# Convolving K and V over two PSUM banks at once, with split softplus buffers, grouped ScalarE functions, narrower weight loads and a new loop order

**Profile.** One profiled execution on the slowest core, in us unless ns is written; L12 is line 12 of the kernel. 1 busy time (PEld: TensorE's weight loads), 2 busy tenths in 40 slices (PEclk: granted clock), 3 DMA queues, 4 the chain that ended last, 5 costly groups with the idle time before them and its releaser, 6 DMA issues.

```text
span 1106.8 us, 20427 instructions; the slowest of 8 cores (1075.1 to 1106.8 us)
## 1 busy us (share of the span) xinstructions
PE 968.4 (87%) x6572; PEld 856.7 (77%) x6572; DVE 784.5 (71%) x1916; ACT 596.4 (54%) x1335; POOL 727.2 (66%) x997
## 2 busy tenths in 40 slices
PE   6377898989999999898899999999999979777995
PEld 3266787969797988786888888888887969666884
DVE  4567484948696979695868787869696955423898
ACT  2656474765675757574666666766566731112331
POOL 3277666776878787776777878777878776212341
PEclk9586798998999999999999999999999999765998
DMA  4001404020202030404020303021202020510100
GB/s 133 26 20 27 58 23 63 23 67 23 68 23 68 23 68 22 68 22 68 23 68 21 70 21 70 22 68 23 68 23 49 23 49 23 162 43 1 58 30 20
DMA packets 128745, 50.50 MB, mean 46 GB/s; under 512 B 69760, under 2 KB 124032, under 8 KB 128640
## 3 DMA queue, kind: packets, MB, share of 16 engines
q1 hardware_dynamic: 128640, 49.20, 19.3%
HBM read 37.06 MB, written 12.12 MB: 44 GB/s over the span
## 4 chain that ended last, share of the span: by engine, by line
PE 44%; DVE 26%; DMA 12%; issue 8%; ACT 7%; SPq 1%; POOL 1%; DVEq 0%; POOLq 0%; ACTq 0%
PE a L1490 14%; PE ch L1490 8%; DMA wh<-in_heads 7%; PE tiF L1490 5%; PE tiL L1490 5%; PE lvF L1490 4%; DVE pre L1007 4%; PE lvL L1490 4%; DMA scr_T<-bT 2%; DVE tiF L1163 2%; DVE pre L1005 2%; DVE whh L964 2%; DVE tiF L1171 2%; DVE tiL L1175 1%; DVE bY L1166 1%
## 5 line engine op out<-in xcount | busy, mean ns | idle before, releaser
L602 POOL TENSOR_TENSOR NTK<-NTK,PB 128x256 f32<-128x256 f32 x192 | 129.5, 674 | 95.9 <-issue 55.2
L1007 DVE SCALAR_TENSOR_TENSOR pre<-a,const,pre 128x511 f32<-128x511 f32 (+2 forms) x240 | 176.9, 737 | 2.5 <-ACT pre L715 2.4
L1490 PE MATMUL lvF<-FF,NTK 128*128 128x128 f32 x896 | 129.8, 290 | 10.4 <-DVE AT L1088 5.7
L1490 PEld LDWEIGHTS lvF<-FF,NTK 128*128 128x128 f32 x896 | 115.3, 200 | 17.6 <-POOL FF L605 10.7
L1088 DVE COPY_PREDICATED AT<-mask,lvF 128x256 f32<-128x256 uint32 x112 | 58.2, 520 | 96.5 <-PE lvF L1490 95.9
L1490 PE MATMUL lvL<-FL,NTK 128*128 128x64 f32 x896 | 116.4, 273 | 4.5 <-DVE NTK L1074 3.4
L1490 PEld LDWEIGHTS lvL<-FL,NTK 128*128 128x128 f32 x896 | 114.1, 196 | 7.7 <-issue 4.7
L605 POOL TENSOR_TENSOR FF<-FF,PB 128x512 f32<-128x512 f32 x96 | 108.8, 1134 | 0.0
L834 ACT COPY U<-ch 128x128 f32<-128x128 f32 x128 | 34.0, 266 | 120.0 <-PE ch L1490 119.0
L715 ACT ACTIVATE pre<-a,const 128x512 f32<-128x512 f32 x80 | 55.5, 694 | 70.4 <-PE a L1490 69.8
L1490 PE MATMUL a<-xh,whh 128*128 128x512 f32 x192 | 80.6, 420 | 12.5 <-DVE pre L1007 9.9
(11 more groups left out here) (329 smaller groups left out, 2807.1 us busy)
## 6 DMA issues: line engine op xcount, KB each, us to landing
wh<-in_heads SPq DMA_DIRECT2D x16, 512.0 KB, 7.5
scr_A<-NTK SPq DMA_DIRECT2D x32, 256.0 KB, 2.7
TM<-scr_T SPq DMA_DIRECT2D x16, 512.0 KB, 4.2
TT<-scr_TT SPq DMA_DIRECT2D x16, 512.0 KB, 5.5
fsp<-in_experts SPq DMA_DIRECT2D x6, 384.0 KB, 3.4
ow<-in_o_w SPq DMA_DIRECT2D x16, 128.0 KB, 3.0
wh<-in_experts SPq DMA_DIRECT2D x3, 384.0 KB, 4.2
R<-in_xT SPq DMA_DIRECT2D x2, 512.0 KB, 6.0
```

Of the source, the lines that this page charges most:

```text
L602: nc.gpsimd.tensor_tensor(kl, kl, bcast(pl[:, :, 1:2], [P, C * HALF // n, n]), ALU.mult)
L1007: nc.vector.scalar_tensor_tensor(dst[:, back:], src[:, 0:TH - back], w, dst[:, back:], ALU.mult, ALU.add).then_inc(conv_done if end else c ...
L1490: return nc.tensor.matmul(o, l, r, start=start, stop=stop)
```

**Old kernel.**

| | before |
|---|---|
| median of 3 runs | 1109.89 us (1105.56 to 1115.6) |
| profiled execution, span of the slowest core | 1106.8 us |
| PE (TensorE matmul) busy | 968.4 us, 87% |
| PEld (weight load) busy | 856.7 us, 77% |
| DVE (VectorE) busy | 784.5 us, 71% |
| ACT (ScalarE) busy | 596.4 us, 54% |
| POOL (GpSimd) busy | 727.2 us, 66% |
| chain that ended last | PE 44%, DVE 26%, DMA 12%, issue 8%, ACT 7% |
| granted TensorE clock, mean by core | 0.923 to 0.944 of full speed |

**Computes.**

```python
def _short_conv(x, w):            # 4 taps along the tokens, then SiLU
    xp = jnp.pad(x, ((0, 0), (K - 1, 0), (0, 0)))
    y = sum((xp[:, i:i + T, :] * w[:, i] for i in range(K)))
    return jax.nn.silu(y)

def step(S, inp):                 # scan over the tokens, for each head
    q_t, k_t, v_t, g_t, b_t = inp
    S = S * jnp.exp(g_t)[..., None]
    err = v_t - jnp.einsum('bhk,bhkv->bhv', k_t, S)
    S = S + b_t[..., None, None] * (k_t[..., None] * err[..., None, :])
    o_t = jnp.einsum('bhk,bhkv->bhv', q_t, S)
    return (S, o_t)

q, k, v = (_short_conv(hidden_states @ w, conv_w) for each of q, k, v)
gk = -jnp.exp(A_log)[:, None] * jax.nn.softplus(hidden_states @ f_w1 @ f_w2 + dt_bias)
beta = jax.nn.sigmoid(hidden_states @ b_w)
q, k = _l2norm(q) * Dk ** (-0.5), _l2norm(k)
o = _kda_scan(q, k, v, gk, beta)
o = o * jax.lax.rsqrt(jnp.mean(o * o, axis=-1, keepdims=True) + EPS_NORM) * o_norm_w
o = (o * jax.nn.sigmoid(gate)).reshape(B, T, H * Dv) @ o_w

x = _layernorm(x + attention(x))
x = _layernorm(x + moe(x))        # shapes: x (4, 1024, 256), H 16, Dk = Dv = 128
```

**Modification.** K and V are each projected for both halves into one PSUM tensor of two banks, A12, and convolved there as one row of 1024 tokens; Q is convolved last, over 512 tokens, with the last four L tokens in front of it in the other bank. The separate halo operations and the buffer for the three kept columns are gone, and pre is one buffer of 1024 instead of two of 512. The softplus buffer fsp exists once for each half. The input for the residual is loaded straight into acc. From level 4 on, the left operand of the level products (KR) is loaded with 112, 96 or 66 columns instead of 128, and the last tt_ product loads 66 instead of 64. Each engine's list of pieces is reordered, ScalarE's so that equal functions stand closer together.

```diff
+WIDER = 2
+WIDE = HALF + WIDER
-KL, QF, KF, VL, VF = range(5)
-CONVS = {KL: ("k", L), QF: ("q", F), KF: ("k", F), VL: ("v", L), VF: ("v", F)}
+CK, CV, CQ = range(3)
+CONVS = {CK: "k", CV: "v", CQ: "q"}
 NCONV = len(CONVS)
+KL, KF, QF = range(3)
-        pre = sb("pre", [P, 2, TH])
-        tail = sb("tail", [P, 3, HALO])
+        pre = sb("pre", [P, HALVES * TH])
-        fsp = sb("fsp", [P, 4, TH])
+        fsp = sb("fsp", [P, HALVES, 4, TH])
+        A12 = ps("a12", HALVES)
+        A = [ps("a0"), A12[:, 0:TH], A12[:, TH:]]
+        TURNED_BANK = {KL: 1, KF: 2, QF: 1}
+        TURNED = len(TURNED_BANK)
+        qtail_ps = A[1][:, TH - TAPS:]
+        def left_rows(l):
+
+            return max(P - (1 << l), WIDE) if l >= LOW else P
...
-            def keep_tail(n, x):
-
-
-                wait(act, conv_done, cv(n - 1, VF))
-                if x == QF:
-                    act.wait_ge(qtail_mm, n + 1)
-                    nc.scalar.copy(tail[:, 0], qtail_ps[:, TAPS - HALO:]).then_inc(tail_q, 1)
-                else:
-                    act.wait_ge(proj_done, cv(n, x))
-                    nc.scalar.copy(tail[:, 1 if x == KL else 2], A[BANK[x]][:, TH - HALO:])
-
-            @of_head(0)
             def tap(n, x):
 
                 act.wait_ge(proj_done, cv(n, x))
 
-                wait(act, silu_done, cv(n, x) - 2)
-                w = convw[:, "qkv".index(CONVS[x][0]), n, HALO:TAPS]
-                nc.scalar.activation(pre[:, cv(n, x) % 2], A[BANK[x]][:], ACT.Copy, scale=w).then_inc(tap_done, 1)
+                wait(act, silu_done, cv(n, x) - 1)
+                src, dst = (A[2], pre[:, 0:TH]) if x == CQ else (A12[:], pre[:])
+                w = convw[:, "qkv".index(CONVS[x]), n, HALO:TAPS]
+                nc.scalar.activation(dst, src, ACT.Copy, scale=w).then_inc(tap_done, 1)
...
+                scale_ow(p)
+                square_o(o)
                 f_start(n, L)
+                copy_x(4, p, L)
+                copy_x(4, p, F)
                 f_e(n, L)
+                tap(n, CK)
                 take_first(h)
-                scale_ow(p)
-                copy_x(4, p, L)
-                keep_tail(n, KL)
-                tap(n, KL)
-                keep_tail(n, QF)
-                tap(n, QF)
-                square_o(o)
-                copy_x(4, p, F)
+                copy_x(5, p, L)
+                f_start(n, F)
+                f_e(n, F)
                 f_l(n, L)
-                silu(n, KL)
-                copy_x(5, p, L)
-                tap(n, KF)
-                silu(n, QF)
-                f_start(n, F)
+                copy_x(5, p, F)
+                copy_x(6, p, L)
+                f_l(n, F)
+                silu(n, CK)
+                init_kr(n, L)
+                copy_u(p, 0)
+                tap(n, CV)
+                f_d(n, L)
+                gate(n)
+                copy_u(p, 1)
+                f_d(n, F)
+                copy_x(6, p, F)
+                raise_blocks(h)
+                init_kr(n, F)
+                copy_u(p, 2)
+                silu(n, CV)
+                tap(n, CQ)
+                copy_u(p, 3)
+                copy_u(p, 4)
+                silu(n, CQ)
                 squares(n, KL)
-                f_e(n, F)
-                copy_x(6, p, L)
-                init_kr(n, L)
-                f_d(n, L)
+                squares(n, KF)
+                copy_u(p, 5)
+                lower_t(h)
+                squares(n, QF)
+                copy_u(p, 6)
+                copy_u(p, 7)
+                copy_krt(h, F)
+                copy_krt(h, L)
                 if n == 0:
                     betas()
-                copy_x(5, p, F)
-                copy_u(p, 0)
-                keep_tail(n, VL)
-                tap(n, VL)
-                f_l(n, F)
-                silu(n, KF)
-                tap(n, VF)
-                copy_u(p, 1)
-                copy_x(6, p, F)
-                raise_blocks(h)
-                copy_u(p, 2)
-                f_d(n, F)
-                copy_u(p, 3)
-                squares(n, QF)
-                copy_u(p, 4)
-                silu(n, VL)
-                lower_t(h)
-                copy_u(p, 5)
-                init_kr(n, F)
-                squares(n, KF)
-                copy_u(p, 6)
-                copy_krt(h, L)
-                silu(n, VF)
-                gate(n)
-                copy_u(p, 7)
-                copy_krt(h, F)
...
-            def conv(n, x, backs=range(1, TAPS)):
-
-                name, s = CONVS[x]
-                src, dst = A[BANK[x]], pre[:, cv(n, x) % 2]
-                at = "qkv".index(name)
-                if 1 in backs:
+            def conv(n, x, back):
+
+                if back == 1:
                     dve.wait_ge(tap_done, cv(n, x))
-                for back in backs:
-                    t = HALO - back
-                    w = convw[:, at, n, t:t + 1]
-                    if back > 1:
-                        dve.wait_ge(conv_step, (HALO - 1) * (cv(n, x) - 1) + back - 1)
-                    end = back == HALO
-                    if s == F:
-                        if back > 1:
-                            dve.wait_ge(halo_step, HALO * (3 * n + (QF, KF, VF).index(x)) + back - 1)
-                        nc.vector.scalar_tensor_tensor(dst[:, 0:back], tail[:, at, HALO - back:], w, dst[:, 0:back],
-                                                       ALU.mult, ALU.add).then_inc(halo_step, 1)
-                    nc.vector.scalar_tensor_tensor(dst[:, back:], src[:, 0:TH - back], w, dst[:, back:], ALU.mult, ALU.add
-                                                   ).then_inc(conv_done if end else conv_step, 1)
+                else:
+                    dve.wait_ge(conv_step, (HALO - 1) * (cv(n, x) - 1) + back - 1)
+                w = convw[:, "qkv".index(CONVS[x]), n, HALO - back:TAPS - back]
+                if x == CQ:
+                    src, dst = A12[:, TH - back:HALVES * TH - back], pre[:, 0:TH]
+                else:
+                    src, dst = A12[:, 0:HALVES * TH - back], pre[:, back:]
+                nc.vector.scalar_tensor_tensor(dst, src, w, dst, ALU.mult, ALU.add).then_inc(conv_done if back == HALO else conv_step, 1)
...
             def proj(n, x):
-                name, s = CONVS[x]
-                if x == KL:
+                if x == CK:
 
                     wait(pe, r_init, half(n - 1, F))
-                elif x == QF:
-                    pe.wait_ge(tail_q, n + 1)
-                else:
-
-                    pe.wait_ge(conv_done, cv(n, x - 2))
-                    if x == VL:
-
-                        pe.wait_ge(sq_done, TURNED * n + TURN[KL] + 1)
-                at = {"q": WQ, "k": WK, "v": WV}[name]
-                with_x(A[BANK[x]][:], n, at, s).then_inc(proj_done, 1)
-
-            @of_head(0)
-            def proj_qtail(n):
-
-                wait(pe, r_init, half(n - 1, L))
-                with_x(qtail_ps, n, WQ, L, slice(TH - TAPS, TH)).then_inc(qtail_mm, 1)
+                else:
+                    pe.wait_ge(conv_done, cv(n, x) - 1)
+                at = {"q": WQ, "k": WK, "v": WV}[CONVS[x]]
+                if x == CQ:
+                    with_x(qtail_ps, n, at, L, slice(TH - TAPS, TH))
+                else:
+                    with_x(A[1], n, at, L)
+                with_x(A[2], n, at, F).then_inc(proj_done, 1)
...
+                rows = left_rows(l)
                 for b in range(C):
-                    ins = mm(LV[s][:, b * x * HALF:(b + 1) * x * HALF], KR[:, h % 2, s, b], right[:, :, b])
+                    ins = mm(LV[s][0:rows, b * x * HALF:(b + 1) * x * HALF], KR[:, h % 2, s, b, 0:rows], right[:, :, b])
                 ins.then_inc(lvl_mm[s], 1)
...
-                        ins = mm(narrow(TI[s])[0:HALF, b], XL[:, s, b], right[:, b])
+                        ins = mm(narrow(TI[s])[0:WIDE, b], XLW[:, s, b * HALF:b * HALF + WIDE], right[:, b])
...
             for h in range(-1, H):
                 n, p, o = h + 1, h - 1, h - 2
+                if n == 0:
+                    betas()
+                level(0, h, F)
                 proj_f(n, L)
                 level(0, h, L)
                 x_(4, p, L)
-                proj(n, KL)
-                proj_qtail(n)
-                level(0, h, F)
+                x_(4, p, F)
                 t_(4, p, L)
-                proj(n, QF)
-                if n == 0:
-                    betas()
                 level(1, h, F)
-                x_(4, p, F)
+                proj(n, CK)
                 tt_(4, p, L)
-                level(1, h, L)
-                proj_f(n, F)
                 t_(4, p, F)
-                level(2, h, F)
                 x_(5, p, L)
                 tt_(4, p, F)
-                proj(n, KF)
+                level(2, h, F)
+                t_(5, p, L)
+                proj_f(n, F)
+                x_(5, p, F)
+                tt_(5, p, L)
+                level(1, h, L)
+                x_(6, p, L)
+                level(3, h, F)
                 level(2, h, L)
```

(116 more changed lines are left out.)

162 lines of the change are left out of this document (69 added, 93 removed).

**Effect.** The edit cost 0.91% of the run time.

| | before | after |
|---|---|---|
| median of 11 runs each | 1109.49 us | 1122.66 us |
| ratio to before | 1 | 1.0091, 95% interval 1.0060 to 1.0122 |
| profiled execution, span of the slowest core | 1106.8 us | 1111.9 us |
| VectorE / ScalarE busy | 784.5 / 596.4 us | 782.7 / 519.1 us |
| granted TensorE clock, by core | 0.923 to 0.944 | 0.903 to 0.917 |

What follows compares the result with a forecast made beforehand. No single engine was taken as the wall, TensorE busy for 94.7 of 100 us; 1 us from narrower loads plus 1 from shorter waits a head over 17 rounds gives 1110 - 34 = 1076 us, range 1038 to 1112.

Steps and rivals of the forecast that it cites:

- forecast gain: Head loop: 2 us a head reach the end, over 17 rounds 34 us, more in stretches like that at 500 us.
- narrower weight loads: TensorE, 24 load instructions of each half at 112, 96 and 66 columns: 0.8 us a head saved, counted as 1.
- shorter waits: TensorE in the head loop: waits for the other engines shrink, 1 us a head reaching the end.
- VectorE's saving: Convolutions: 14.9 us a head become at most 11.1, at least 3.8 us less, most of it off the path.
- ScalarE's saving: Table loads of a head: about five instead of eight, some 3.8 us less, most of it off the path.
- strongest counter-argument: K, V, Q share one bank pair, Q's Silu last: 1.5 us a head more, 1135 us; chance of slower 0.14.

**Why the prediction was wrong.**

**The main cause.** The change made the kernel 0.9% slower (ratio 1.0091, interval 1.0060 to 1.0122) because its new order leaves TensorE sparse in the second half of each round, and its granted clock then falls to 1.2 GHz for a while in most rounds: 4.58 us a round against 0.85 before, and rounds of 56.07 us against 54.98. That is shown by one run: with nine useless multiplies a round put into the sparse places, TensorE had 2 us more work, the half-clock time fell to 0.31 us a round, and the kernel ran at 0.9887 (0.9850 to 0.9925) of the time before, 2.0% faster than the changed one. With two pieces of TensorE's own work moved into the sparse places and nothing added, the half-clock time fell to 1.01 us and the ratio to 1.0038 (1.0006 to 1.0070). A line through the changed kernel's 88 rounds gives 0.41 us for each us at half clock. By this estimate the 3.7 us more than before cost 1.5 us a round, more than the whole loss of 1.1; the filled kernel's rounds are in fact 1.5 us shorter.

**What is left without the clock.** The prediction forecast 2 us less a round, 34 us in all. With the clock restored by the useless multiplies a round took 54.60 us, 0.4 us less than before. So the clock explains why the kernel became slower, and not why the forecast gain is missing: its two terms, 1 us from narrower weight loads and 1 us from shorter waits, failed on their own, as told below.

**The Trainium skill on this.** "TensorE: Matmul & The Clock Gate", section "What's actually happening", says that "the default state is throttled, and activity releases the throttle". This case's traces agree: in one round the clock falls at the end of and behind the stretch where TensorE was busy for 7.18 of 10 us, and it stays at 1.00 in the same part of a round once that is filled to 8.66 us.

**VectorE's saving: the size was right, its worth was not.** The prediction said at least 3.8 us a head less on the convolutions; it was 5.0 us, (237.9 - 157.7) / 16. It called most of this off the path. With 4.0 us a round given back to VectorE by useless operations that read the same PSUM banks, the kernel took 1.0442 of the time before, with rounds 2.3 us longer. So the saving did matter, and without it the new order is some 4% slower than the old one. What spends it is the new order as a whole: Q's sums come last, and the chain of the state (u, s, y) stands with less other work of TensorE between its links. Which of these counts most was not separated; the bank pair and the order were not undone one without the other.

**Part of VectorE's saving never came.** VectorE's busy time stayed at 784.5 and 782.7 us although the convolutions fell by 80 us. Operations that the change did not touch became slower: in the whole span, the three small sums and one small copy before,

```profile
L1140 DVE COPY bY<-bM 64x8 f32<-64x8 f32 x16 | 3.0, 187 | 0.6
...
L1025 DVE TENSOR_SCALAR ssum<-sqs 128x8 f32<-128x8 f32 x16 | 2.7, 166 | 0.0
L1026 DVE TENSOR_SCALAR ssum<-sqs 128x4 f32<-128x4 f32 x16 | 2.6, 165 | 0.0
L1024 DVE TENSOR_SCALAR nsum<-sqs 128x8 f32<-128x8 f32 x16 | 2.6, 163 | 4.3 <-ACT sq L748 4.3
```

and after:

```profile
L1119 DVE COPY bY<-bM 64x8 f32<-64x8 f32 x16 | 21.1, 1321 | 0.6
...
L1004 DVE TENSOR_SCALAR ssum<-sqs 128x8 f32<-128x8 f32 x16 | 15.0, 936 | 0.0
L1003 DVE TENSOR_SCALAR nsum<-sqs 128x8 f32<-128x8 f32 x16 | 14.1, 884 | 4.4 <-ACT sq L741 4.4
...
L1005 DVE TENSOR_SCALAR ssum<-sqs 128x4 f32<-128x4 f32 x16 | 10.8, 672 | 0.0
```

These are 50 us more, and the subtraction of the softplus adds 10 (24.1 to 33.9). The rest of the missing 78 us, 18 us, is spread over other operations and was not traced. The timeline of core 7 shows what stands beside them, VectorE and then GpSimd:

```profile
490.38 1.23 DVE L1005 TENSOR_SCALAR ssum<-sqs 128x4 f32<-128x4 f32 x1
```

```profile
490.32 1.27 POOL L573 TENSOR_TENSOR FF<-kd,dd 128x512 f32<-128x512 f32 x1
```

An operation on four columns starts while GpSimd multiplies 512 and ends with it, at 491.6 us. Before the change GpSimd had come to the end of its work ahead of these very sums and waited for them (18.7 us in 15 rounds on the slowest core, 0.3 us after), so they were short. "SBUF — State Buffer" of the Trainium skill, section "Who interferes with whom", has the rule that a VectorE copy or tensor_scalar in its two-port mode and a GpSimd operation block each other, and that the later one waits to the end; the row agrees. With the three sums moved to ScalarE, TensorE's wait behind them vanished and so did the 35 falls of the clock in 88 rounds that had begun right behind it. But the falls in the state chain stayed, the half-clock time rose to 5.86 us a round, and the kernel stayed at 1.0070 (1.0038 to 1.0103). So this blocking makes one of the two sparse places, and moving these sums alone gained nothing.

**ScalarE's saving: right in size, without a gain that shows.** Eight table loads a head became five, 61.6 us in all ((127 - 79) times 1.283 us), as forecast. It went into waiting: ScalarE waits 242.6 us for TensorE at its copies of U alone, against 119.0 before. No run put this load back alone.

**Narrower weight loads: wrong.** They were to bring 1 us a round to the end. In the kernel before, narrow loads alone gave 1.0025 (0.9989 to 1.0062) and rounds of the same 54.98 us; in the changed kernel, full loads gave 1.0038 (1.0015 to 1.0062), 0.5% faster than narrow. The loads were faster (66 columns 140 ns, 128 columns 191 ns; by these rows the 24 loads of half L give back some 0.6 us a round), but they stand in the half of the round where TensorE waits anyway, and there the time became longer waits. The step that failed took TensorE's busy share of 94.7 us in 100 for a bound everywhere in the round.

**Shorter waits: wrong.** TensorE's waits were to shrink by 1 us a round; its idle time grew from 3.2 to 4.7 us. The prediction's own strongest counter-argument, with a price of 1.5 us a round, had two halves. That each projection would wait for the whole convolution before it, as K, V and Q share one pair of banks, did not come: TensorE's waits for the convolutions' output fell from 4.9 to 1.7 us in the loop of core 4. That Q comes last and holds up the end of the round came true in part, by Q's sums and not by its Silu: TensorE got a new wait of 1.7 us a round on that core, 20.7 us in 12 rounds, for VectorE's copy of the q-k sums (qk). That the rounds grew by 1.1 us, near the price of 1.5, is luck, since the price had no gain taken off and what cost the time was the clock. The prediction had no term for the clock, though the profile before showed 1.00 in the stretch with TensorE busy for 94.7 us of 100 and 0.97 in the one with 87.5.

**What to carry to other kernels.**

In a kernel whose TensorE is over 90% busy, look at the distribution of its idle time over a round before valuing a saving: work taken from a sparse place buys nothing and can cost the clock, here by estimate 1.5 us more of each 56 us round. If the granted clock of such a loop is below 1.00, try to fill the sparse places, with real work if there is some and with useless multiplies otherwise; nine a round gave 2.0% here, and moving two real pieces gave most of the clock back. After a new order, compare the durations of operations that were not touched: small ones that grew four- to sevenfold led here to two engines that now block each other.

**What the runs showed of the hardware.**

- With no single wait of TensorE over 1.9 us on core 4, its clock still fell in most rounds. It fell behind two sparse places, the waits in the state chain and the wait for qk. The sum of idle time did not decide it: 5.4 us a round with two pieces moved had 1.01 us at half clock, 4.7 us in the changed kernel had 4.58.
- A VectorE operation on 128x8 in SBUF took 163 ns on average while GpSimd stood waiting and 884 ns once it fell beside GpSimd's operations; a useless one of 448 columns took 771 ns with both inputs in SBUF and 672 ns with one in PSUM, and six a round of the first made rounds 4.0 us longer against 2.3 us for the second.
- A convolution piece of 1023 columns over two PSUM banks took 1270 ns, against 737 ns for 511: the second 512 columns cost 0.53 us.
